# First attention: output weights split ahead of the four-bit value, four lines later in one slot, second maximum ahead of an eviction

## The edit

Three changes to the step list of the first attention (rms is false): in slot 0 the second output tile, and with it GpSimd's four output weight splits, comes before the value; in slot 1 the first four lines of ScalarE come after pv instead of at the head of the slot; in every slot the second maximum comes before the first projection tile's eviction.

```diff
--- before.py
+++ after.py
@@ -106,11 +106,13 @@
         tiles = [K, Q0, Q1] if b in (0, 2) else [Q2, Q3, V]
     t = [("tile", x, half, ahead) for x in tiles]
     roots = rms and b in (1, 3)
-    s = [("pt_split",)] + ([] if rms else [("dq_lines", 0)])
-    s += [("scores", 0), ("mask", 0), ("max", 0, 0)] + t[0:1] + [("max", 1, 0), ("exp", 0), ("normalise", 0)] + t[1:2]
+    s = [("pt_split",)] + ([] if rms or b == 1 else [("dq_lines", 0)])
+    s += [("scores", 0), ("mask", 0), ("max", 0, 0)]
+    s += t[0:1] + [("max", 1, 0)] if rms else [("max", 1, 0)] + t[0:1]
+    s += [("exp", 0), ("normalise", 0)] + t[1:2]
     s += [] if rms else [("exp", 1)]
     s += [("q_rms_turn", 1 if b == 1 else 0)] if roots else []
-    s += [("pv",)] + ([("exp", 1)] if rms else [])
+    s += [("pv",)] + ([("exp", 1)] if rms else [("dq_lines", 0)] if b == 1 else [])
     s += [("roots", 1 if b == 1 else 0)] if roots else []
     s += [("k_rms", half)] if rms and tiles[0] == K else []
     s += t[2:3] + [("normalise", 1)] + ([] if rms else [("dq_lines", 1), ("dq_top", 0)]) + [("out", 0)]
@@ -120,7 +122,7 @@
     if rms:
         s += [("out", 1), ("q_rms", half, 0 if tiles[0] == K else 1)]
     else:
-        s += [("dq_value",), ("out", 1)]
+        s += [("out", 1), ("dq_value",)] if b == 0 else [("dq_value",), ("out", 1)]
     return s + [("transpose",)]
```

## The computation

```python
# first attention, on the layer-normalised x
scores = jnp.einsum('bskgd,btkd->bkgst', qh, kh) * scale
scores = jnp.where(causal, scores, jnp.finfo(scores.dtype).min)
probs = jax.nn.softmax(scores, axis=-1)
attn = jnp.einsum('bkgst,btkd->bskgd', probs, vh)
return attn.reshape(Bq, Sq, NHEADS * HEAD_D) @ w_dense.T
...
# last layer: how its weights come out of their codes
w = NF4_CODE[q.reshape(-1)]
w = w.reshape(-1, BLOCK) * absmax[:, None]
```

## Baseline

| | |
|---|---|
| time, median of 3 (us) | 1870.94 |
| lowest, highest (us) | 1867.58, 1871.05 |
| profiled execution: its time, its span (us) | 1867.38, 1865.7 |
| TensorE busy (us) | 1758.1 (94%) |
| VectorE, ScalarE, GpSimd busy | 70%, 47%, 42% |
| granted TensorE clock, mean | 0.976 |

### Its profile

The page is one execution under the profiler, slowest core; times in us unless marked ns, Lnnn a source line. Parts: engine busy times, 40 slices in busy tenths (PEclk is TensorE's granted clock), DMA queues, the critical chain, the costliest instruction groups (busy, mean ns, idle before and its releaser), DMA issues.

```text
span 1865.7 us, 28754 instructions
## 1 busy us (share of the span) xinstructions
PE 1758.1 (94%) x8864; PEld 1454.7 (78%) x8864; DVE 1314.9 (70%) x2317; ACT 877.7 (47%) x2288; POOL 780.6 (42%) x924
## 2 busy tenths in 40 slices
PE   8999999999999978997899999999999997889999
PEld 7787888878788858785778787878787886668887
DVE  5788888788887755335677777777777777655555
ACT  3666655655665444122344444444444444454543
POOL 4334436253442522135535353545454524244442
PEclk9999999999999988989899999999999999899999
DMA  4112213221221301001010100000000002022111
GB/s 141 35 63 79 90 34 96 72 62 62 79 83 41 116 1 57 1 1 35 29 29 28 28 28 28 28 28 28 28 28 28 23 0 79 0 69 67 56 56 46
DMA packets 47711, 87.77 MB, mean 47 GB/s; under 512 B 6576, under 2 KB 6576, under 8 KB 47536
## 3 DMA queue, kind: packets, MB, share of 16 engines
q1 hardware_dynamic: 47664, 87.19, 14.9%
HBM read 77.73 MB, written 9.44 MB: 47 GB/s over the span
## 4 chain that ended last, share of the span: by engine, by line
PE 54%; DVE 7%; POOL 3%; ACT 3%; issue 2%; DVEq 0%; POOLq 0%; ACTq 0%
PE ring L307 9%; PE ring L308 9%; PE ring L309 9%; PE scores L307 3%; PE scores L308 3%; PE scores L309 3%; PE turned L307 3%; PE turned L308 3%; PE turned L309 3%; PE turned L786 2%; PE scores L700 2%; DVE root L345 1%; PE turned L772 1%; PE turned L750 1%; PE turned L779 1%
## 5 line engine op out<-in xcount | busy, mean ns | idle before, releaser
L307 PE MATMUL ring<-xt_hi,w_lo 128*128 128x512 f32 x768 | 304.7, 397 | 4.8 <-DVE qt_lo L925 1.5
L309 PE MATMUL ring<-xt_hi,w_hi 128*128 128x512 f32 x768 | 303.7, 395 | 0.0
L308 PE MATMUL ring<-xt_lo,w_hi 128*128 128x512 f32 x768 | 303.6, 395 | 0.0
L307 PE MATMUL ring<-wd_hi,ot_lo 128*128 128x512 f32 x512 | 208.5, 407 | 14.7 <-DVE ot_lo L901 10.8
L799 ACT CAST pt_hi<-turned 128x512 fp32r<-128x512 f32 x192 | 100.6, 590 | 251.5 <-PE turned L779 248.3
L308 PE MATMUL ring<-wd_lo,ot_hi 128*128 128x512 f32 x512 | 203.0, 396 | 0.0
L309 PE MATMUL ring<-wd_hi,ot_hi 128*128 128x512 f32 x512 | 202.7, 396 | 0.0
L565 POOL TENSOR_SCALAR sq_hi<-sq 128x512 fp32r<-128x512 f32 x80 | 54.9, 687 | 296.1 <-ACT sq L825 290.2
L307 PEld LDWEIGHTS ring<-xt_hi,w_lo 128*128 128x128 f32 x768 | 145.0, 189 | 38.1 <-issue 2.3
L309 PEld LDWEIGHTS ring<-xt_hi,w_hi 128*128 128x128 f32 x768 | 144.6, 188 | 34.6
L541 ACT ACTIVATE lv_early<-code_early 128x512 f32<-128x512 f32 x224 | 123.3, 629 | 102.3 <-POOL code_early L532 89.8
(11 more groups left out here) (247 smaller groups left out, 4457.5 us busy)
## 6 DMA issues: line engine op xcount, KB each, us to landing
w_raw<-w_attn_dram SPq DMA_DIRECT2D x96, 256.0 KB, 3.2
wd_raw<-w_dense_dram SPq DMA_DIRECT2D x64, 256.0 KB, 2.7
code_early<-codes_dram SPq DMA_DIRECT2D x28, 256.0 KB, 2.9
absmax_early<-absmax_dram SPq DMA_DIRECT2D x56, 128.0 KB, 3.1
kept_dram<-deq_early SPq DMA_DIRECT2D x28, 256.0 KB, 2.0
stage<-kept_dram SPq DMA_DIRECT2D x28, 256.0 KB, 2.7
code_late<-codes_dram SPq DMA_DIRECT2D x14, 256.0 KB, 2.8
absmax_late<-absmax_dram SPq DMA_DIRECT2D x28, 128.0 KB, 2.9
```

Source lines behind the costliest of these rows:

```text
L307: nc.tensor.matmul(o, l_lo, r_hi, start=start, stop=False)
L308: nc.tensor.matmul(o, l_hi, r_lo, start=False, stop=False)
L309: return nc.tensor.matmul(o, l_hi, r_hi, start=False, stop=stop)
```

## On the chip

Run time went up by 0.53%.

| | before | new kernel |
|---|---|---|
| median (us) | 1870.94 of 5 | 1878.28 of 5 |
| lowest, highest (us) | 1867.58, 1872.20 | 1877.41, 1885.51 |
| ratio, 95% interval | | 1.0053, 1.0037 to 1.0068 |
| profiled execution: its time, its span (us) | 1867.38, 1865.7 | 1878.28, 1876.6 |
| granted TensorE clock, mean | 0.976 | 0.973 |

What follows compares the result with a forecast made beforehand. TensorE, busy for 94% of the span, was taken as the bound. Six turns lose 6.6 us, the last gains 0.7, and 1.3 comes off for contention: +4.6 us, 1875.5 us, range 1867 to 1881 us.

Steps and rivals of the forecast that it cites:

- The direction: Whole kernel: slower by over 0.2% was given 0.48, within 0.2% 0.30, faster by over 0.2% 0.22.
- the chain: First attention, value's store through weight loads, splits and centring to ot_lo: unbroken, so six turns lose 6.6 us.
- TensorE's wait for the last output weight split (wd_lo): Slot 1 of the first attention: this wait goes, about 0.75 us a turn, but returns as a longer later wait.
- The slip of the store: SyncE's store of the value, with code load and next attention weights queued behind it: 1.1 us later.
- 1.3 us off in all: Three weight splits in the chain: part of their 7.6 us is contention, so 1.3 us is taken off the loss.
- The 0.7 us that the last turn was to gain: Last turn of the first attention: it has no such chain, so it gains 0.7 us.
- Where TensorE would wait: At ot_lo, placed in slot 2: the removed 0.75 us returns there, with 1.1 us on top, in six turns.
- The second maximum: VectorE, ahead of the eviction: its 1.4 us fits in idle time and is worth nothing on TensorE.
- the four late lines: ScalarE's four lines placed after pv: they lie in slack, with no time counted for them.
- The strongest way to the other side: Three weight splits run uncontended, about 2 us shorter; chain ends no later, removed waits count: 1866 us; no separate chance given.

## Review

### Why the prediction came out as it did

**The main cause.** In slot 0 the change lets GpSimd split the four output weights before it forms the value. SyncE issues its loads and stores in one fixed order, and in it the three projection weights of the next slot stand behind the store of that value. So they leave later, GpSimd splits them later, centres the next codes later, ScalarE's four lines at the head of slot 2 start later, and TensorE waits for the bank of the K tile (13.8 us in 6 waits, none before). With the order of value and splits undone and all else kept, the kernel took 1868.77 us beside 1869.28 of the kernel before. With the new kernel's order kept on every compute engine, and only those three loads issued ahead of the store, it took 1862.84 us in place of 1878.28. Counted from the store of slot 3's value, the K tile's eviction came 1.2 to 2.4 us later than before in the six turns, and each turn grew by that same time within 0.1 us.

**The direction and the chain were right.** The prediction said that TensorE's wait for the last output weight split (wd_lo) would go, and that it and 1.1 us more a turn would come back in slot 2, since the store and the weight loads behind it slip. The wait for wd_lo went (3.9 us in 5 waits before, none now), and the turn became longer, 83.9 us against 82.2.

**The slip of the store was mis-sized.** It was put at 1.1 us a turn. In one turn compared, with slot 0 near 300 us and both traces lined up at the store of the slot ahead (280.89 us before, 284.72 us now, so 3.83 us are taken off), it was 314.22 - 3.83 - 307.10 = 3.3 us. The prediction let the splits start at 296.5 us and last 9.2 us, as they had before; it wrote 305.5 us for their end, where its own terms give 305.7. They started at 300.85 - 3.83 = 297.0 us and took 10.6 us (300.85 to 311.43). The first wd_hi took 1.50 us and two of the wd_lo 1.61 and 1.81 us, where in the old place they took 0.62 and mostly 1.3 us. In the new place the first two of these meet VectorE's maxima over the lines, and the last its scaling of the probabilities. VectorE's timeline of the new kernel:

```profile
300.65 1.22 DVE L550 SCALAR_TENSOR_TENSOR lv_early<-lv_early 128x1024 f32<-128x1024 f32 x1
301.90 0.98 DVE L552 TENSOR_TENSOR lv_early<-lv_early 128x512 f32<-128x512 f32 x1
...
309.58 0.69 DVE L897 TENSOR_TENSOR p<-p,rsum 128x512 f32<-128x512 f32 x1
```

The first split, started at 300.85 us, ended at 302.35, after the first of these (301.87), and the second, 0.69 us in a quiet place, took 0.98. The Trainium skill, in "SBUF — State Buffer", section "SBUF: two separate sides", says that the port pair which VectorE and GpSimd share is an exclusive lock: of a VectorE instruction with two SBUF inputs and a GpSimd instruction that reads SBUF, the one that starts first has the pair for its whole length and the other blocks. These rows agree with that in their order, and in their durations within 0.2 us; no run here took the two apart.

**More of the slip was given back than foreseen.** Of 3.3 us at the store, 2.1 us were left at the K tile's eviction. The first load landed 3.3 us after its issue instead of 3.9, which the prediction did not have, and the three splits took 7.0 us (320.46 to 327.48) instead of 7.6; the latter over six turns is 3.2 us, where the prediction took 1.3 us off in all. So two sizes missed in opposite directions, and that they partly cancel was luck. A turn ended 1.7 us longer on average, against (6.6 - 1.3) / 6 = 0.9 us predicted: 10.4 us in the six turns against 5.3. The 0.7 us that the last turn was to gain are not there either: the kernel before has no wait for wd_lo in that turn, and from the last slot-3 store to the end the new kernel is 0.2 us shorter. By the medians of its own five runs the change is 7.3 us, against 4.6 us predicted, and the measured time lies within the range.

**Where TensorE would wait was half right.** The prediction named ot_lo, at the first output tile of slot 2, as the place. Most of the new wait lies one tile earlier, 2.63 us in the turn compared for the K tile's bank at the third projection tile, which counts as the same delay met sooner.

**The clock was not in the prediction.** TensorE's waits rose by only 6.1 us over the six turns that grew by 10.4. In three of them the granted clock stood at 0.50 for about 3.4 us behind the new wait, and TensorE then met no wait for ot_lo; in the other three the clock stayed at 1.00 and TensorE waited another 1.4 us there. The two kinds of turn took 83.95 and 83.90 us on average, which fits a chain through ScalarE and VectorE to ot_lo that sets the time either way.

**The second maximum and the four late lines.** They were called worth nothing. With the maximum alone undone the new kernel took 1878.42 us; with both kept and the swap undone the kernel took 1868.77 us. Both fit. No run here put the swap in without the late lines. In the new kernel the centred code for slot 1 came at 314.75 us, long after the head of that slot, so there the lines could not have started at the head.

**The strongest way to the other side** was that the three splits of the projection weights would run uncontended, some 2 us shorter, and the chain would end no later. They did run 0.6 us shorter, and the chain ended 2.1 us later.

### What to carry to other kernels

When a step moves on one engine, look up what stands behind its result in every in-order queue, the DMA issuer's above all: here the delayed store cost nothing by itself, and the weight loads queued behind it, which did not need it, cost 1.7 us a turn. To issue the loads with no open dependency first was worth 0.27% on the old kernel and 0.8% on the new one. In a trace, add up time lost at the lower clock as well as the waits, as a sum of waits alone would have shown 6.1 of 10.4 us here. A wait removed on the bounding engine is a gain only if the next wait on it does not end at a time fixed by another chain; with the queue out of the way the removed 0.69 us of waiting for wd_lo came back whole in the next wait, for ot_lo.

### What the runs showed of the hardware

Work that starts earlier on GpSimd can take longer there. With the projection weights loaded ahead of the store in the new kernel, the same three splits of them took 9.7 us instead of 7.0, as they now ran beside VectorE's work in slot 1. VectorE's timeline in that run, beside the 2.36 us w_lo that began at 307.92 us and the 1.59 us w_hi at 310.26 us:

```profile
307.90 1.22 DVE L897 TENSOR_TENSOR p<-p,rsum 128x1024 f32<-128x1024 f32 x1
309.40 1.97 DVE L550 SCALAR_TENSOR_TENSOR lv_early<-lv_early 128x1024 f32<-128x1024 f32 x1 [0.27 <-ACT lv_early L543]
```

Both engines stretch: the maximum over 1024 elements took 1.97 us here and 1.22 us in a quiet place, and a w_lo has a median of 1.3 us. Of the time that GpSimd gained by not waiting for the loads (5.71 us in this turn of the new kernel), 2.7 us went into this.

The granted TensorE clock can fall behind a short wait. In the new kernel it fell from 1.00 to 0.50 behind waits for the K tile's bank of 2.24, 2.21 and 2.02 us, and not behind those of 2.54, 2.63 and 2.13 us in the other three turns, so the length of that wait alone does not say which.
